# Routed experts and quantised FFN on one core: the first tile's gate and up products placed inside the last three slots

### What is the reference?

```python
def _layernorm(x, axis=-1, eps=1e-05):
    m = jnp.mean(x, axis=axis, keepdims=True)
    v = jnp.var(x, axis=axis, keepdims=True)
    return (x - m) / jnp.sqrt(v + eps)
...
        expert_ids = jnp.minimum(tid // tokens_per_expert, E - 1)
        out = jnp.zeros_like(hidden_states)
        for e in range(E):
            g = jax.nn.silu(jnp.einsum('bsd,fd->bsf', hidden_states, Wg[e]))
            u = jnp.einsum('bsd,fd->bsf', hidden_states, Wu[e])
            y = jnp.einsum('bsf,df->bsd', g * u, Wd[e])
            out = jnp.where((expert_ids == e)[..., None], y, out)
...
        h = jax.nn.silu(bit_linear(x, w_gate)) * bit_linear(x, w_up)
        h = rms_norm(h, ln_weight)
        return bit_linear(h, w_down)
    x = x + _L0_xattn_ref(_layernorm(x, axis=-1), itok_BxS_13_99985, ctx_2048, ctx_2048, ctx_2048)
    x = x + _L0_ffn_ref(_layernorm(x, axis=-1), L0_ffn_w_gate, L0_ffn_w_up, L0_ffn_w_down, L0_ffn_ln_weight)
    return x
```

### Which lines change?

`FIRST`, which sets the slots in which the first FFN tiles are prepared, goes from NS - 4 to NS - 6. Tile 0's statistics now stand in slot 13, tile 1's in slot 14 and tile 2's in slot 16, and row maximum, inverse, factor, rounding and cast follow in the slots after. The DMA transpose of tile 0's rows is issued behind the ternary weights of chunk 8 and not behind those of chunk 11. Chunks 0, 1 and 2 of tile 0's gate and up products stand in slots 16, 17 and 18 (`WITH_TILE` = NS - 3), between the transposes and the second product of the slot; chunk 3 stands behind the last transposes of hidden rows. Their SiLU (ACT), product (DVE), weighting (POOL) and one square (ACT) are placed in the same slots. For tile 0 all four chunks use one pair of PSUM banks (6 and 7), and from tile 1 on three pairs rotate. In slot 14 the third weight mean (`MEAN`) now comes behind tile 0's maximum, inverse and factor on DVE. Tile 1 uses the order of `CHAIN_FIRST`, by which the second SiLU of a tile comes after the rounding of the tile before. The buffer of discarded squares is now a part of `w_junk`.

```diff
--- before.py
+++ after.py
@@ -180,7 +180,7 @@
         qT = [CTf[:, i * F // 2:(i + 1) * F // 2].bitcast(BF16).rearrange("p (k t) -> p k t", k=FK)
               for i in range(2)]
         res = [CTf[:, F + (1 + i) * D:F + (2 + i) * D] for i in range(RES)]
-        junk = CTf[:, F:F + D].bitcast(BF16)
+        junk = w_junk[:, 0:F // 2]
         g_b = [S1[:, 2 * F + (4 + i) * D:2 * F + (5 + i) * D] for i in range(RING)]
         stb = sb("stb", [P, 2, 6], F32)
         mvb = sb("mvb", [P, 2, 2], F32)
@@ -193,7 +193,7 @@
         nmax_ps = [bank[1][:, 0:P], bank[5][:, 0:P]]
         z_ps, y_ps, xt_ps, ht_ps = bank[0:2], bank[2:4], bank[4], bank[5]
         d_ps = bank[0:2]
-        gate_ps, up_ps = [bank[4], bank[5], bank[2]], [bank[6], bank[7], bank[3]]
+        gate_ps, up_ps = [bank[6], bank[4], bank[2]], [bank[7], bank[5], bank[3]]
         sort_ps, inv_ps = bank[6], bank[7]
         CT_BANK = [4, 5, 2, 3, 6, 7, 1, 2, 6, 7, 6, 7, 6, 7, 2, 1]
         ct_ps = [bank[b] for b in CT_BANK]
@@ -347,9 +347,11 @@
 
         MERGE = 7
 
-        FIRST = NS - 4
-        CHAIN_FIRST = (NT - 1,)
+        FIRST = NS - 6
+        WITH_TILE = NS - 3
+        CHAIN_FIRST = (1, NT - 1)
 
         LAST_PS = [bank[b] for b in (5, 7, 2, 3)]
 
@@ -373,7 +375,7 @@
 
         def pair(n):
 
-            return n % 2 if n < 2 * NC else n % RING
+            return 0 if n < NC else n % RING
 
         def col(t, c, n=1):
             return t[:, c:c + n]
@@ -419,6 +421,8 @@
             for piece in range(4 * WN):
                 load(sp, piece)
             for c in range(3 * WN):
+                if c == 3 * WN - 3:
+                    tile_qxT(0, 0)
                 weights_T(c)
                 if c < WN:
                     load(sp, 2 * (c + 2 * WN))
@@ -426,7 +430,6 @@
                 if c == 2 * WN - 1:
 
                     sp.dma_start(lnw, ln_weight.partition_broadcast(P)).then_inc(lnw_in, 16)
-            tile_qxT(0, 0)
 
             def step(u, par):
                 if live(u + 1):
@@ -588,7 +591,15 @@
                         pool.wait_ge(wT_ok[c % 2], 16 * (c // 2))
                     nc.gpsimd.tensor_scalar(w_tern[c % 2][:, :], w_chunk(c).bitcast(I32), 1.0, -1.0,
                                             ALU.min, ALU.max).then_inc(w_q, 1)
-            pool.wait_ge(lnw_in, 16)
+                if t == WITH_TILE:
+                    x_steps(1, 1)
+                    pool.wait_ge(lnw_in, 16)
+                if t == WITH_TILE + 1:
+                    x_scalars(2, 0)
+                if WITH_TILE <= t < NS:
+                    weigh(0, 0, t - WITH_TILE)
+            weigh(0, 0, 3)
 
             def step(u, par):
                 if live(u - 1):
@@ -611,7 +622,7 @@
                 if live(u - 3) and not last(u):
                     scatter(u - 3, 1 - par)
 
-            for u in range(NT + 3):
+            for u in range(1, NT + 3):
                 step(u, u % 2)
 
 
@@ -742,9 +753,7 @@
                 nc.scalar.activation(g_b[n % RING], gate_ps[pair(n)], ACT.Silu, scale=sx[:, par, 6:7]).then_inc(gs_ok, 1)
 
             def square(u, par, half):
-                if u == 0:
-                    act.wait_ge(y_ok, NS)
+                act.wait_ge(w_abs, 3 * WN)
                 act.wait_ge(hb_ok, NC * u + 2 * (half + 1))
                 if past(u, 1) or half:
                     act.wait_ge(sq_ok, 2 * u + half)
@@ -791,14 +800,29 @@
                 if t + 2 < NS:
                     slot_xh(t + 2)
                 u = t - FIRST - 1
+                if u == 0:
+                    act.wait_ge(w_q, 2 * WN - 1)
                 if u in (0, 1):
                     tile_xc(u, u)
-                if u == 0:
-                    tile_xi(0, 0)
                 weight_abs(t)
+                if t == WITH_TILE:
+                    act.wait_ge(w_q, 2 * WN)
+                    act.wait_ge(b_gu, 1)
+                if t >= WITH_TILE:
+                    silu(0, 0, t - WITH_TILE)
+                if t == WITH_TILE + 1:
+                    tile_xc(2, 0)
+                if t == WITH_TILE + 2:
+                    square(0, 0, 0)
                 slot_hh(t)
                 if t + 3 < NS:
                     slot_xn(t + 3)
+                if u in (0, 1):
+                    tile_xi(u, u)
+            silu(0, 0, 3)
+            tile_xi(2, 0)
 
             def step(u, par):
                 if live(u - 1):
@@ -806,7 +830,7 @@
                 if live(u):
                     act.wait_ge(b_gu, u + 1)
                     silu(u, par, 0)
-                if live(u + 1):
+                if live(u + 1) and u != 1:
                     tile_xi(u + 1, 1 - par)
                 if live(u) and u not in CHAIN_FIRST:
                     silu(u, par, 1)
@@ -822,7 +846,7 @@
                     silu(u, par, 3)
                     square(u, par, 0)
 
-            for u in range(NT + 1):
+            for u in range(1, NT + 1):
                 step(u, u % 2)
             last_out(0)
             last_out(2)
@@ -971,6 +995,30 @@
                 pe.wait_ge(hl_ok, s + 1)
                 product(y_ps[s % 2], hT[s % 2], off, 1, 0).then_inc(y_ok, 1)
 
+            def gate_up(u, par, c):
+                if c == 0:
+                    pe.wait_ge(b_qT[par], 8 * (u - par) + 16)
+                n = NC * u + c
+                for w, ps, done in ((0, gate_ps, gate_ok), (1, up_ps, gu_ok)):
+                    if w == 0 and 1 <= n < NC:
+                        pe.wait_ge(hb_ok, n)
+                    if w == 0 and n == NC:
+                        pe.wait_ge(hl_ok, NS)
+                    if w == 0 and n == NC + 1:
+                        pe.wait_ge(added, NS)
+                    if w == 0 and n > NC + 1:
+                        pe.wait_ge(hb_ok, n - RING + 1)
+                    block_w = WT[:, w * up0 + c * WCH:w * up0 + (c + 1) * WCH].rearrange(
+                        "p (c k i) -> p k c i", c=WCH // D, k=KC)
+                    for k in range(KC):
+                        done_by = nc.tensor.matmul(ps[pair(n)].rearrange("p (c i) -> p c i", i=P), qxT[par][:, k, :],
+                                                block_w[:, k, :, :], start=(k == 0), stop=(k == KC - 1))
+                    done_by.then_inc(done, 1)
             slot_xt(0)
             transpose_group(7)
             pe.wait_ge(off_ok, NX + 1)
@@ -1007,26 +1055,16 @@
                     slot_xt(t + 2)
                 if t - 1 in MEAN:
                     weight_total(MEAN[t - 1])
+                if t == WITH_TILE:
+                    for i in range(2):
+                        pe.wait_ge(wT_ok[i], 16 * WN)
+                    pe.wait_ge(w_mean, 3)
+                if t >= WITH_TILE:
+                    gate_up(0, 0, t - WITH_TILE)
                 slot_y(t - 1)
             slot_ht(NS - 1)
...
+            gate_up(0, 0, 3)
+            slot_y(NS - 1)
 
             def down(u, par, part):
 
@@ -1072,18 +1110,10 @@
                         down(u - 2, par, c - 1)
 
 
-            for i in range(2):
-                pe.wait_ge(wT_ok[i], 16 * WN)
-            pe.wait_ge(w_mean, 3)
-            gate_up(0, 0, 0)
-            slot_y(NS - 1)
-            for c in range(1, NC):
-                gate_up(0, 0, c)
             step(1, 1)
 
             for i in range(2):
                 pe.wait_ge(wT_ok[i], 16 * 3 * WN // 2)
-            pe.wait_ge(added, NS)
             for u in range(2, NT + 3):
                 step(u, u % 2)
 
@@ -1523,15 +1553,17 @@
                     slot_xl(t + 2)
                 if u == 2:
                     tile_qx(0, 0)
+                if t == WITH_TILE + 1:
+                    tile_mean(2, 0)
                 if MERGE <= t < MERGE + NX:
                     merge(t - MERGE, t)
                 if t + 3 < NS:
                     slot_stats(t + 3)
                 slot_add(t - 2)
-                if t == NS - 1:
-                    slot_add(NS - 2)
                 if u - 1 in (0, 1):
                     tile_max(u - 1, u - 1)
+                    tile_inv(u - 1, u - 1)
+                    tile_factor(u - 1, u - 1)
                 if t - 1 in MEAN:
 
                     w = MEAN[t - 1]
@@ -1541,14 +1573,25 @@
                                                  ALU.mult, ALU.max))
                     link(nc.vector.tensor_scalar(col(wq127, w), col(wmean, w), 1.0 / QMAX / ROOT_SCALE, None, ALU.mult))
                     nc.vector.reciprocal(col(wscale, w), col(wmean, w)).then_inc(w_mean, 1)
-                if u - 1 in (0, 1):
-                    tile_inv(u - 1, u - 1)
-                    tile_factor(u - 1, u - 1)
+                if t >= WITH_TILE:
+                    hidden(0, 0, t - WITH_TILE)
+                if t == NS - 1:
+                    hidden_max(0, 0, 0)
+                    slot_add(NS - 2)
+                if t == WITH_TILE:
+                    tile_qx(1, 1)
+                    dve.wait_ge(added, NX + 3)
+                    tile_stats(2, 0)
+                if t == WITH_TILE + 1:
```

(31 more changed lines are left out.)

### Where does the old version spend its time?

How to read it: one execution, slowest core, us unless ns; L and a number is a source line. 1 busy time by engine, 2 the same in 40 slices (tenths; PEclk the granted TensorE clock), 3 DMA queues, 4 the chain that set the end, 5 groups by cost and what they waited for, 6 DMA issues and landing times.

```text
span 326.7 us, 5627 instructions
## 1 busy us (share of the span) xinstructions
PE 302.2 (93%) x1505; PEld 151.3 (46%) x1505; DVE 245.0 (75%) x565; ACT 215.0 (66%) x305; POOL 231.0 (71%) x298
## 2 busy tenths in 40 slices
PE   1889889999999999969789999999999999999993
PEld 1645645554555555534334444444444444444451
DVE  5789677657874666844877889889898898986591
ACT  3677678768666744414687777887769877787530
POOL 2255675237687678933787798999888999898554
PEclk9999999999999999999999999999999999999999
DMA  6989689007898397750044144443353523444303
GB/s 211 336 303 388 211 303 393 17 0 130 257 224 227 66 123 200 114 97 18 0 81 80 37 94 103 82 107 85 79 113 65 114 73 90 102 80 109 83 15 131
DMA packets 75615, 43.64 MB, mean 134 GB/s; under 512 B 66048, under 2 KB 66048, under 8 KB 75456
## 3 DMA queue, kind: packets, MB, share of 16 engines
q1 hardware_dynamic: 72784, 34.09, 43.8%
q0 software_dynamic: 2800, 9.18, 8.0%
HBM read 22.81 MB, written 4.19 MB: 83 GB/s over the span
## 4 chain that ended last, share of the span: by engine, by line
PE 67%; DVE 8%; POOL 7%; issue 6%; DMA 5%; ACT 4%; SPq 1%; POOLq 0%; DVEq 0%; ACTq 0%
PE psum L1027 28%; PE psum L934 22%; PE psum L1045 13%; DMA STAGE<-experts_dram 3%; PE psum L913 2%; POOL STAGE L583 2%; DVE CT L1228 2%; ACT CT L628 2%; PE psum L927 2%; POOL STAGE L542 1%; DMA CT<-STAGE 1%; POOL w_tern L589 1%; POOL out_dram L569 1%; DMA STAGE<-STAGE 1%; ACT CT L653 1%
## 5 line engine op out<-in xcount | busy, mean ns | idle before, releaser
L1027 PE MATMUL psum<-WT,STAGE 128*128 128x512 bf16 x512 | 120.0, 379 | 4.5 <-DMA STAGE<-STAGE 2.6
L542 POOL TENSOR_TENSOR STAGE<-STAGE 128x512 f32<-128x512 f32 x64 | 81.2, 1270 | 26.2 <-DVE STAGE L1435 25.6
L1027 PEld LDWEIGHTS psum<-WT,STAGE 128*128 128x128 bf16 x512 | 49.9, 98 | 65.4 <-DVE STAGE L1435 2.9
L1045 PE MATMUL psum<-WT,CT 128*128 128x512 bf16 x256 | 64.4, 379 | 1.0 <-DMA CT<-STAGE 1.0
L1435 DVE SCALAR_TENSOR_TENSOR STAGE<-psum,sx,STAGE 128x512 f32<-128x512 f32 x64 | 47.8, 748 | 16.0 <-PE psum L1027 7.8
L934 PE MATMUL psum<-CT,xT 128*128 x228 | 52.3, 379 | 2.8 <-DVE CT L1228 1.9
L742 ACT ACTIVATE STAGE<-psum,sx 128x512 f32<-128x512 f32 x64 | 43.2, 676 | 17.4 <-PE psum L1027 17.2
L934 PE MATMUL psum<-CT,hT 128*128 x228 | 52.3, 379 | 0.6 <-issue 0.6
L761 ACT ACTIVATE STAGE<-STAGE,sh 128x2048 int16<-128x2048 f32 x15 | 30.0, 2002 | 25.8 <-DVE sh L1499 25.8
L1045 PEld LDWEIGHTS psum<-WT,CT 128*128 128x128 bf16 x256 | 24.8, 98 | 31.5 <-DMA CT<-STAGE 1.9
L1442 DVE TENSOR_REDUCE sh<-STAGE 128x1 f32<-128x1024 f32 x31 | 37.4, 1207 | 0.9 <-POOL STAGE L542 0.9
(11 more groups left out here) (164 smaller groups left out, 418.2 us busy)
## 6 DMA issues: line engine op xcount, KB each, us to landing
STAGE<-w_gate_dram SPq DMA_DIRECT2D x8, 512.0 KB, 9.3
STAGE<-w_up_dram SPq DMA_DIRECT2D x8, 512.0 KB, 9.2
STAGE<-w_down_dram SPq DMA_DIRECT2D x8, 512.0 KB, 5.2
STAGE<-experts_dram SPq DMA_DIRECT2D x3, 1024.0 KB, 8.4
STAGE<-experts_dram SPq DMA_DIRECT2D x2, 512.0 KB, 9.6
STAGE<-ln_weight_dram SPq DMA_DIRECT2D x1, 1024.0 KB, 5.8
X<-x_dram,idx POOLq DMA_INDIRECT x16, 5.8
STAGE<-STAGE SPq DMA_TRANSPOSE x16, 2.4
```

The costliest lines, as they stand in the source:

```text
L542: nc.gpsimd.tensor_tensor(hw[par][:, c * D:(c + 1) * D], h[:, c * D:(c + 1) * D], lnw[:, c * D:(c + 1) * D], ALU.mult).then_inc(hw_ok, 1)
L1027: done_by = nc.tensor.matmul(ps[pair(n)].rearrange("p (c i) -> p c i", i=P), qxT[par][:, k, :], block_w[:, k, :, :], start=(k == 0), stop= ...
L1045: done_by = nc.tensor.matmul(d_ps[par].rearrange("p (c i) -> p c i", i=P), qT[par][:, k, :], rows_w[:, k, :, :], start=(k == 0), stop=(k = ...
```

### How fast was the old version?

| | |
|---|---|
| median of three runs | 329.44 us (328.84 to 330.28) |
| time of the profiled execution | 328.51 us |
| its span on the core | 326.7 us |
| PE busy | 302.2 us (93%) |
| DVE busy | 245.0 us (75%) |
| POOL busy | 231.0 us (71%) |
| ACT busy | 215.0 us (66%) |
| granted PE clock | 0.999 |

### What was predicted before the run?

PE was taken to bound the kernel in the slots and from 170 us on, with idle time at the seam between. 9.6 - 2.1 - 1.5 = 6.0 us off gave 323.4 us, range 321.0 to 326.2 us.

### Did it help?

Change in run time: -0.8%.

The median fell from 329.51 to 327.06 us (six runs each), a ratio of 0.992 with a 95% interval of 0.9895 to 0.9946. The kernel is faster by 2.45 us; 6 us had been forecast. The span of the profiled execution went from 326.7 to 325.0 us, by 1.7 us.

What follows compares the result with a forecast made beforehand.

Steps and rivals of the forecast that it cites:

- The idle time that was there to win: Between the slots' last transposes and the first down product: PE idle 9.6 of 26.1 us, beside 76 matmuls.
- The wait in slot 16 for tile 0's rows: In slot 16 PE waits 2.1 us for tile 0's transpose, behind weight chunk 8, which the third weight mean delays.
- The new seam: Between slots and FFN, the last addition into X and the chain to the first down product may cost 1.5 us.
- The way to the other side: Slots 14 to 18: added vector work makes PE wait 2.3 us each, ending at 331.3 us; chance of slower 0.03.

### Why was the prediction wrong in size?

The direction was right: the kernel is faster, by 2.45 us (329.51 to 327.06 us, ratio 0.992, 0.9895 to 0.9946). The main cause of the gain is that TensorE (PE) loses 4.0 us of its 6.2 us of idle time at the seam between slots and FFN, as the rows, maxima, factors and casts of the first tiles are ready earlier. Of that, 2.3 us is handed back behind it, 1 us of it because the quantised hidden rows of tile 1 come only 2.7 us earlier than before.

Both halves of the change add to the gain. With the rows prepared in the slots but the products of tile 0 left behind them, PE was 3.9 us ahead at the first down product, nearly as much as with both, but the kernel took 328.06 us, 1.0 us more than with both. Where PE starts its products inside the slots, tile 1's cast of hidden rows comes another 1.1 us earlier, and in all five kernels with the rows prepared early the end follows that cast by 152.6 to 152.9 us. The preparation alone is worth 1.5 us by the medians, but only 0.7 us between runs with a granted clock of 0.998 or more, and 0.6 us between the profiled spans, so its share of the gain is not settled. The products' 1.0 us is the same in each comparison.

**The idle time that was there to win (predicted 9.6 us, measured 6.2).** This is the step that failed. The prediction set 76 matmuls against the 26.1 us from the end of the slots to the first down product. The trace has 92: two gate and up chunks of tile 2 stand ahead of the first down product in PE's order, 16 matmuls or 3.5 us, which were counted as idle. The waits view of the kernel before said so too, with 2.6, 1.9 and 1.0 us on its three lines at the seam, 5.5 us in all. Had this sum been set against the 9.6 us, the error would have been seen. This term alone takes 3.4 us off the forecast gain of 6.0 us and leaves 2.6 us, against 2.45 us in the medians and 1.7 us in the profiled spans.

**The wait in slot 16 for tile 0's rows (predicted 2.1 us, measured 2.1 for the stretch, of which 1.3 is this wait).** The prediction let the third weight mean delay the weight transpose ahead of the rows, by which they land at about 131.7 us; they landed at 131.65 us. What it missed is that PE itself would come later to this point. From the start of slot 16's first product to tile 0's first gate product PE needs 3.03 us of work and took 5.15 us. The waits view puts 1.3 us of this to the transpose of the rows and 0.4 us to the ACT output that the transposes of x need; the other 0.4 us stand beside no listed wait. So the rows were as late as predicted, and that the whole stretch also came to 2.1 us is in part luck, as 0.8 us of it has other reasons. With the rows' transpose issued ahead of weight chunk 8, one number in the code, the wait for them was gone and the kernel took 325.48 us, 1.6 us less.

**The new seam (predicted 1.5 us, measured 2.3 in the profiled runs, and elsewhere than placed).** It was put at the last addition into X and at the chain to the first down product. Neither costs anything: PE works on without a wait to that product at 166.0 us. The loss lies behind it, as the lead over the kernel before shows: 3.95 us at the first down product, 2.9 us at tile 1's, 2.0 us from tile 4's on, 1.7 us at the end of the span.

- At tile 1 about 1 us goes. Its hidden rows are cast at 172.3 us, 2.7 us earlier than before, while PE had come 4.0 us earlier; the down product follows the cast by 5.04 us. What held the chain was GpSimd's order: the two scale factors of tile 2 stood behind three weighting steps of tile 1, and SiLU and VectorE waited 1.2 and 1.1 us on them. With only these factors moved ahead, the kernel took 326.09 us, 1.0 us less, though PE reached the first down product no sooner.
- At tile 4's down product 0.9 us goes. PE waits 0.7 to 0.8 us there in every kernel with the rows prepared early, and not in the kernel before. No run takes this wait away, so its cause stays open (last section).
- The last 0.3 us goes near the end, behind 305 us.

**The way to the other side**, PE waiting 2.3 us in each of slots 14 to 18 for VectorE's work on the rows, did not come: in slots 14, 15, 17 and 18 the trace lists no wait of PE at all, and neither of its two waits in slot 16 is on VectorE.

The sum with the measured terms is 6.2 - 2.1 - 2.3 = 1.8 us, the 1.7 us between the profiled spans but for rounding. It has to come out so, as the last term was read from the loss of lead in these same two traces; the 2.45 us between the medians has the granted clock in it as well. The range of 321.0 to 326.2 us missed because its centre stood on the wrong count; its width covered the small terms, not an error in the largest.

With both obstacles taken away (rows' transpose ahead of chunk 8, factors of tile 2 ahead of tile 1's weighting) the kernel took 324.89 us, 4.6 us below the kernel before, nearly the sum of the two single effects below the changed kernel (2.2 of 2.6 us).

### What carries over to other kernels?

Before an idle time is worked out as elapsed time less work, take the work from the counts in that engine's own timeline up to the very instruction that ends the stretch, and compare the difference with the waits view: here 9.6 against 5.5 us. When the bounding engine is moved ahead at a seam, look also at the first two items behind it, and at which step of the other engines' chain did not move along; a small scalar step queued behind large ones of a later need is a thing to look for early. A gain of the size of a kernel's own scatter (here 328.3 to 330.4 us) is compared between runs of a like granted clock before it is shared out among parts of a change. Transposes that are needed soon go ahead of those needed late when one queue issues both.

### What did the runs show of the hardware?

A DMA transpose of hidden rows lands 4.3 us after its issue in the median of each of the six kernels, but the one for tile 4 took 6.0 us in the changed kernel. The DMA view, asked for 207 to 208 us, has a packet of instructions in the transpose's last stretch:

```profile
q1 hardware_dynamic: 73, 0.01, 7.5%
q8 instruction: 1, 0.02, 5.8%
```

In the next microsecond two last packets of the transposing queue follow, when the others have long ended:

```profile
q1 hardware_dynamic: 2, 0.00, 0.3%
```

In the other four kernels with the rows prepared early it is the same: PE starts tile 4's down product 5.9 to 6.0 us after the transpose is issued, such a packet of instructions lies 3.5 to 4.0 us after the issue, and two packets of the transposing queue follow at 4.5 to 5.0 us. But the kernel before has the packet too, and at the same place of its own transpose for tile 4, issued at 206.00 us. These are its rows for 209 to 210 us:

```profile
q1 hardware_dynamic: 582, 0.14, 77.9%
q8 instruction: 1, 0.02, 6.5%
```

No late packets follow there, the transpose landed 4.5 us after its issue, and PE did not wait for it at 211.40 us. So a fetch of instructions in the last stretch is not enough for a late transpose. That it delays one of the 16 DMA engines, and the transpose where that engine still has packets of it to move, would fit all six traces. No run moved the fetch, so this is argued and not shown, and the cause of the wait at tile 4 stays open.

The Trainium skill, "DMA: Bandwidth & Descriptors", section "Queues, rings and completion order", says that each DMA engine takes turns between its queues at whole packets, and the section "Why a DMA increments its semaphore by 16 and not by 1" that a transfer over 16 engines is complete only when each has added its part. By that one late engine would hold the whole transpose. The two late packets agree with it in the five kernels that have them; no run here shows on which engine the fetch ran.
